# A two-layer transformer kernel: order of gathers, accumulations and index copies in the expert loop

### What does this kernel compute?

```python
x = hidden_states.reshape(-1, h)
probs = jax.nn.softmax(x @ gate_weight.T)
top_val, top_idx = lax.top_k(probs, TOP_K)              # TOP_K = 8
...                                                      # some experts are rerouted to similar ones
order = jnp.argsort(flat_e)
tok = order // TOP_K
xs = x[tok]
gu = lax.ragged_dot(xs, jnp.swapaxes(gate_up_proj, 1, 2), group_sizes)
gate, up = jnp.split(gu, 2, axis=-1)
hact = jax.nn.silu(gate) * up
y = lax.ragged_dot(hact, jnp.swapaxes(down_proj, 1, 2), group_sizes)
w = top_val.reshape(-1)[order]
out = jnp.zeros_like(x).at[tok].add(y * w[:, None])
```

### What was edited?

The gather now comes first in GpSimd's turn, and the accumulation of a tile is issued two turns behind its tile. VectorE copies the row numbers: the source rows (`st_tok`) beside the tile's weight column, the target rows (`st_dst`) just before the output product. On VectorE the weight column's copy now comes before the output product of the older tile. GpSimd's copies and additions are gone; it only waits, increments two semaphores and issues transfers. Two more columns of `slot_rows` exist as padding.

```diff
@@ -1162,40 +1159,33 @@
 
             @block.gpsimd
             def _(pool):
-                st = Steps(pool, pool_steps)
-                column = lambda t: slot_rows[:, t:t + 1] if isinstance(t, int) else slot_rows[:, bass.ds(t, 1)]
-
-                def add_rows(t, b):
-
-                    wait_tile(pool, y_out, 1, t)
-                    st.did(nc.gpsimd.tensor_copy(st_dst[:, b], column(t)))
-                    st.settle()
-                    st.did(nc.gpsimd.tensor_tensor(spare, neg_half[:], neg_half[:], ALU.add))
+                def add_rows(b):
+
                     nc.gpsimd.indirect_dma_start(out=x_sum[b], out_offset=bass.IndirectOffsetOnAxis(ap=st_dst[:, b], axis=0), in_=y[:, b],
                                                  in_offset=None, compute_op=ALU.add).then_inc(y_added[b], 16)
 
                 def turn(before, g, after):
 
                     if after is not None:
-                        t, b, half = after
-                        wait_tile(pool, x_in[b], 16, shift(half, -1))
+                        t, b, _ = after
                         wait_tile(pool, w_read, 1, shift(t, -2))
-                        st.did(nc.gpsimd.tensor_copy(st_tok[:, b], column(t)))
-                        st.settle()
-                        st.did(nc.gpsimd.tensor_tensor(spare, neg_half[:], neg_half[:], ALU.add))
                         wait_tile(pool, xT_mm, 1, shift(t, -2))
-                        st.settle()
-                        st.did(nc.gpsimd.tensor_tensor(spare, neg_half[:], neg_half[:], ALU.add))
+                        pool.sem_inc(slots_known, 1)
+                        slots = slot_rows[:, t:t + 1] if isinstance(t, int) and t < 2 else st_tok[:, b]
                         nc.gpsimd.indirect_dma_start(out=xg[:, b], out_offset=None, in_=h_moe,
-                                                     in_offset=bass.IndirectOffsetOnAxis(ap=st_tok[:, b], axis=0)).then_inc(x_in[b], 16)
+                                                     in_offset=bass.IndirectOffsetOnAxis(ap=slots, axis=0)).then_inc(x_in[b], 16)
                     if before is not None:
-                        t, b, half = before
-                        if not isinstance(t, int) or t:
-                            add_rows(shift(t, -1), 1 - b)
-                used = schedule(pool, turn, st, POOL_M)
+                        t, b, _ = before
+                        if not isinstance(t, int) or t >= 2:
+                            wait_tile(pool, y_out, 1, shift(t, -2))
+                            pool.sem_inc(rows_known, 1)
+                            add_rows(b)
+                used = schedule(pool, turn)
                 pairs = (used + 1) // 2
-                st.base, st.k = pairs * POOL_M + (st.first - 2 * POOL_M), 0
-                add_rows(pairs * 2 + -1, 1)
+                pool.wait_ge(y_out, pairs * 2)
+                pool.sem_inc(rows_known, 1)
+                for b in range(2):
+                    add_rows(b)
                 for b in range(2):
                     pool.wait_ge(y_added[b], pairs * 16)
 
@@ -1272,6 +1262,8 @@
                 def cols(x, n):
                     return x[:, n * COLS:n * COLS + COLS] if isinstance(n, int) else x[:, bass.ds(n * COLS, COLS)]
 
+                column = lambda t: slot_rows[:, t:t + 1] if isinstance(t, int) else slot_rows[:, bass.ds(t, 1)]
+
                 def finish_mod(n):
                     flat = mod[:, 1].rearrange("p j c -> p (j c)")
                     at = lambda j: cols(flat[:, j * C:(j + 1) * C], n)
@@ -1318,17 +1310,19 @@
                         wait_tile(dve, w_read, 1, t)
                         nc.vector.scalar_tensor_tensor(hidden[:, b], gate_act[:, b], row_w[:, b:b + 1], psum[2 + b][:, FI:2 * FI],
                                                        ALU.mult, ALU.mult).then_inc(hidden_done, 1)
-                    if before is not None:
-                        t, b, half = before
-                        wait_tile(dve, y_mm, 1, t, 2)
-                        wait_tile(dve, y_added[b], 16, shift(half, -1))
-                        nc.vector.tensor_tensor(y[:, b], psum[6 + b][:], mod[:, 0, 5], ALU.mult).then_inc(y_out, 1)
                     if after is not None:
                         t, b, half = after
                         e = dve.value_load(tile_expert[0:1, bass.ds(t, 1)], min_val=0, max_val=E - 1)
                         wait_tile(dve, x_in[b], 16, half)
                         wait_tile(dve, hidden_done, 1, shift(t, -2))
+                        nc.vector.tensor_copy(st_tok[:, b], column(shift(t, 2)))
                         nc.vector.tensor_copy(row_w[:, b:b + 1], xg[:, b, bass.ds(e + C, 1)]).then_inc(w_read, 1)
+                    if before is not None:
+                        t, b, half = before
+                        wait_tile(dve, y_mm, 1, t, 2)
+                        wait_tile(dve, y_added[b], 16, shift(half, -1))
+                        nc.vector.tensor_copy(st_dst[:, b], column(t))
+                        nc.vector.tensor_tensor(y[:, b], psum[6 + b][:], mod[:, 0, 5], ALU.mult).then_inc(y_out, 1)
                 def sure(turn):
                     with dve.Fori(1, NT) as i:
                         st.loop(i - 1, DVE_M)
```

More of the change, by code:

```diff
@@ L46 @@
 GN = GT * P
-POOL_M = 10
 DVE_M, DVE_W = 12, 9
@@ L152, in adaln_two_layers @@
         down_scale = sb("down_scale", [P, C])
-        slot_rows = sb("slot_rows", [P, SLOTS + 2], I32)
+        slot_rows = sb("slot_rows", [P, SLOTS + 4], I32)
         tile_expert = sb("tile_expert", [1, SLOTS + 2], I32)
@@ L1096, in adaln_two_layers @@
             st_tok, st_dst = cv(2, 1).bitcast(I32), cv(2, 1).bitcast(I32)
-            spare = cv(1)
             COLS = C // NT
@@ L1101, in adaln_two_layers @@
             (experts_ready, xT_mm, xT_out, gu_mm, gate_done, hidden_done, hT_mm, hT_out, y_mm, y_out,
-             pool_steps) = (psem("m_" + n) for n in
-                            ("experts_ready", "xT_mm", "xT_out", "gu_mm", "gate_done", "hidden_done",
-                             "hT_mm", "hT_out", "y_mm", "y_out", "pool_steps"))
+             ) = (psem("m_" + n) for n in
+                  ("experts_ready", "xT_mm", "xT_out", "gu_mm", "gate_done", "hidden_done", "hT_mm", "hT_out", "y_mm", "y_out"))
             dve_steps = psem("m_dve_steps")
@@ L1108, in adaln_two_layers @@
             y_added = [psem(f"m_y_added{b}") for b in range(2)]
-            w_read = psem("m_w_read")
+            w_read, slots_known, rows_known = psem("m_w_read"), psem("m_slots_known"), psem("m_rows_known")
             def schedule(eng, turn, steps=None, per=0, sure=None):
```

### What did one profiled run look like?

How to read it: one execution, slowest core, us unless ns; L and a number is a source line. 1 busy time by engine, 2 the same in 40 slices (tenths; PEclk the granted TensorE clock), 3 DMA queues, 4 the chain that set the end, 5 groups by cost and what they waited for, 6 DMA issues and landing times. The chain is left out here.

```text
span 2428.8 us, 39558 instructions
## 1 busy us (share of the span) xinstructions
PE 2095.5 (86%) x11188; PEld 1334.3 (55%) x11189; DVE 1001.0 (41%) x2920; ACT 742.7 (31%) x1747; POOL 894.6 (37%) x1464
## 2 busy tenths in 40 slices
PE   4799877888888898888888846999984999999998
PEld 2676544444444444444444423666652887878787
DVE  2467575232444321121122115676753444343432
ACT  0233244221212221121122103676772332322222
POOL 0234302554555565555555535444412101102000
PEclk7899889999999999999999967999997999999999
DMA  7213342676666776666667550000001122122220
GB/s 242 82 67 94 146 137 78 160 187 143 147 153 156 171 171 143 155 165 155 138 168 189 127 130 30 30 31 30 4 1 53 61 70 71 63 75 69 69 70 26
DMA packets 107128, 258.55 MB, mean 106 GB/s; under 512 B 25488, under 2 KB 29200, under 8 KB 106896
## 3 DMA queue, kind: packets, MB, share of 16 engines
q1 hardware_dynamic: 68240, 163.61, 20.6%
q0 software_dynamic: 35552, 88.63, 18.9%
q10 hardware_dynamic: 3232, 4.95, 0.6%
HBM read 196.55 MB, written 59.54 MB: 105 GB/s over the span
## 5 line engine op out<-in xcount | busy, mean ns | idle before, releaser
L1219 PE MATMUL bank<-arena 128*128 x1272 | 459.8, 506 | 22.4 <-issue 19.8
L1236 PE MATMUL bank<-arena 96*128 x632 | 329.7, 647 | 31.5 <-issue 30.7
L1219 PEld LDWEIGHTS bank<-arena 128*128 128x128 f32 x1272 | 237.2, 197 | 180.3 <-issue 58.1
L1174 POOL DMA_INDIRECT x_sum<-arena x158 | 251.3, 1591 | 52.1 <-issue 51.6
L1325 DVE TENSOR_TENSOR arena<-bank,mod 128x512 f32<-128x512 f32 x158 | 109.4, 692 | 388.5 <-PE bank L1236 388.5
L1927 PE MATMUL bank<-x_hi,w_hi 128*128 128x512 f32 x512 | 200.8, 392 | 6.0 <-DVE x_lo L2060 6.0
L1927 PE MATMUL bank<-x_hi,w_lo 128*128 128x512 f32 x512 | 199.4, 389 | 0.0
L1927 PE MATMUL bank<-x_lo,w_hi 128*128 128x512 f32 x512 | 199.3, 389 | 0.0
L1319 DVE SCALAR_TENSOR_TENSOR arena<-arena,bank 128x192 f32<-128x192 f32 x159 | 66.0, 415 | 299.2 <-ACT arena L1255 299.2
L1236 PEld LDWEIGHTS bank<-arena 96*128 96x128 f32 x632 | 111.3, 196 | 133.6 <-issue 132.9
L1189 POOL DMA_INDIRECT arena<-h_moe,arena x160 | 163.6, 1023 | 47.7 <-issue 47.6
(11 more groups left out here) (331 smaller groups left out, 3692.4 us busy)
## 6 DMA issues: line engine op xcount, KB each, us to landing
arena<-in_moe_up SPq DMA_DIRECT2D x64, 768.0 KB, 5.5
ffn_arena<-in_ffn_up SPq DMA_DIRECT2D x64, 512.0 KB, 3.3
arena<-in_moe_down SPq DMA_DIRECT2D x64, 384.0 KB, 6.9
arena<-in_L_wmod SPq DMA_DIRECT2D x12, 1024.0 KB, 6.9
x_sum<-route SPq DMA_DIRECT2D x18, 256.0 KB, 3.0
x_res<-in_L_attn_x SPq DMA_DIRECT2D x1, 4096.0 KB, 17.9
h_moe<-arena SPq DMA_DIRECT2D x16, 256.0 KB, 2.1
x_sum<-x_res SPq DMA_DIRECT2D x16, 256.0 KB, 2.5
```

The lines of the kernel that those rows point to most:

```text
L1174: nc.gpsimd.indirect_dma_start(out=x_sum[b], out_offset=bass.IndirectOffsetOnAxis(ap=st_dst[:, b], axis=0), in_=y[:, b], in_offset=None, c ...
L1219: mm = nc.tensor.matmul(psum[2 + b][:, 0:2 * FI], xgT[:, b, k], up_ring[:, bass.ds((e % RING) * UPW + k * 2 * FI, 2 * FI)], start=(k == 0) ...
L1236: mm = nc.tensor.matmul(psum[6 + b][:], hiddenT[:, b, n], down_ring[:, bass.ds((e % RING) * DOWNW + n * C, C)], start=(n == 0), stop=(n == 1))
```

### How fast was the old version?

| what | value |
| --- | --- |
| median time (3 runs) | 2424.2 us (2418.14 to 2429.67) |
| profiled execution | 2430.61 us, span 2428.8 us |
| busy PE / DVE / ACT / POOL | 2095.5 / 1001.0 / 742.7 / 894.6 us |
| PE busy, clock, DMA share, 800 to 900 us | 91.00 us of 100, 1.00, 0.70 |
| the same, 1100 to 1200 us | 80.74 us of 100, 0.93, 0.64 |

### What was predicted before the run?

The tensor engine, with one wait for gathered rows, bounds the expert loop, then 5.55 us a turn. Most of 84.7 us of waits plus some of the remaining 52 us, 100 us together, gives 2325 us, range 2290 to 2375 us.

### Faster or slower?

Run time went down by 6.2%.

| | before | after |
| --- | --- | --- |
| median time | 2422.65 us (4 runs, 2418.14 to 2429.67) | 2271.45 us (4 runs, 2270.88 to 2277.97) |
| ratio, 95% interval | | 0.938 (0.9351 to 0.9409) |
| profiled execution, span | 2428.8 us | 2270.1 us |
| first to last transposes of the expert loop | 397.5 to 1416.5: 1019.0 us | 395.2 to 1258.4: 863.2 us |
| a turn (159 of them) | 6.41 us | 5.43 us |

What follows compares the result with a forecast made beforehand.

Steps and rivals of the forecast that it cites:

- late gathers: In the expert loop, gathers refilling the row buffer were issued 7 us after the transposes, so rows landed late.
- 84.7 us of waiting: Tensor engine idle before the row transposes until gathered rows landed, 84.7 us; most of it was to go.
- the prediction's own count: Expert loop: 6.41 us a turn against 5.55 us when nothing is late, 0.86 us a turn, 137 us in all.
- about 1 us after the transposes: On GpSimd, the gather, issued ahead of the accumulation, could leave about 1 us after the transposes, against 7 us.
- trip of 5.55 us: Gather issue to its transposes took 5.55 us in the sample; about 10 us would be available after the change.
- the remaining 52 us: Rest of the loop's 137 us gap beside the 84.7 us; some goes, as fewer stops lose less clock.
- I take 100 us together: Total gain in the expert loop: most of the 84.7 us of waits and some of the remaining 52 us.
- The term beside the waits: Part of the 100 us from the remaining 52 us: a tensor engine that stops less also loses less clock.
- 5.55 us a turn: Tensor engine's limit in the expert loop after the change, read from one gate/up group to the next.
- gap of 137 us: Expert loop's 0.86 us a turn above a turn with nothing late, 137 us in all.
- The slower way: In-order VectorE: a late gather holds up output product and accumulation; two instructions cost 0.3 us a turn, 2472 us; slower 0.04.

### Why the direction was right and the size was not

The main cause of the 151 us: the change lets the gather of a tile's rows leave 2.71 us after the transposes that free its buffer, instead of 7.05 us (medians; this distance is called the lag), because it no longer stands behind the output product and the accumulation. Its rows then arrive before the tensor engine needs them even when a load of expert weights shares the DMA engines. Putting one wait back ahead of the gather in the changed kernel, which made it leave 7.63 us after, took the time to 2471.4 us, with 2429.1 us for the kernel before in the same group of runs. The new order alone, with GpSimd's copies and additions kept, took 2301.9 us; the copies moved to VectorE alone, in the old order, 2390.9 us. The times follow the lag:

| kernel | gather after the transposes, median us | waits for rows in the loop, us | loop, us | time, us |
| --- | --- | --- | --- | --- |
| the change | 2.71 | 0 | 863.2 | 2271.5 |
| new order alone | 2.88 | 18.2 | 885.7 | 2301.9 |
| copies alone | 6.19 | 55.4 | 981.8 | 2390.9 |
| the change with GpSimd's old order | 6.20 | 52.3 | 978.0 | 2395.5 |
| before | 7.05 | 76.3 | 1019.0 | 2422.7 |
| the change with a late gather | 7.63 | 102.3 | 1061.1 | 2471.4 |

(The first wait, 8.3 to 8.6 us in each kernel, is left out of the third column. The loop runs from the first to the last transposes, in the profiled execution; the time is the median of the runs.)

Point by point:

- That the late gathers were the cost, and that an earlier issue would end most of the 84.7 us of waiting, was right: 76.3 us went, and the one wait left is that for the first tile. That wait of 8.35 us lies ahead of the first transposes, outside the 1019.0 us of the loop, so beside the waits there were 137 - 76.3 = 60.7 us to gain by the prediction's own count, not 52.
- That the gather would leave about 1 us after the transposes, with about 10 us for a trip of 5.55 us, was too easy. It leaves 2.71 us after, and from issue to transposes there are 8.1 us in the median. The trip of 5.55 us was one sample. In the trace of before, gathers land 3.5 to 7.9 us after issue, and the long trips go with weight loads: 45 of the 46 waits had one beside them. With 60 of the 64 weight loads left out, the kernel before took 2305.8 us instead of 2434.5 in the same group of runs. The Trainium skill, page "DMA: Bandwidth & Descriptors", section "Issuing engines are not separate DMA queues", says that transfers started by different engines run on the same 16 DMA engines and interleave; this pair of runs agrees. The margin is small: with a lag of 2.88 us, 22 gathers still came late, after trips of 7.8 to 8.9 us, and in the change the tensor engine's loads for the transposes still waited for rows for 8.5 us inside the loop, hidden behind its matmuls.
- The step that failed is the size of the sum: "most of the 84.7 us goes, and some of the remaining 52 us ... I take 100 us together". The loop lost 155.8 us. The term beside the waits, some 15 to 25 us in that sum, measured 79.6 us: 60.2 us of busy time and 19.4 us of gaps. Two things make it up. First, a wait costs more than its own length. With 60 of the 64 weight loads left out, the loop of the kernel before fell by 123.2 us, to 895.8 us, and its waits by 74.0 us, to 2.3 us: the tensor engine was also busy for 48.6 us less (888.0 to 839.5), at a granted clock of 1.00 instead of 0.96. That is 1.66 us of loop for each us of wait; counted from the same 895.8 us and 2.3 us, the other three kernels of the table with more than 50 us of waits give 1.62 to 1.65. The traced wait of 1.69 us, followed by matmuls at half clock (0.50, that is 1.2 GHz), cost 3.6 us by an estimate from its rows. The Trainium skill, page "TensorE: Matmul & The Clock Gate", section "HAM oscillation — how this bites in real kernels", describes a loop in which each wait for a transfer leaves the next matmuls throttled. The rows at 1062 to 1065 us agree for that wait, but not each wait did so here: past the first 6 us of the loop the clock was at 0.50 in 19 stretches before, with 46 waits, and in none after the change. Second, the old order costs time even where the tensor engine hardly waits: without the weight loads its waits were 2.3 us and its clock 1.00, and yet the loop was 32.6 us longer than that of the change with its loads (863.2 us) and 44.7 us longer than without them (851.1 us). The rows came just in time. The tensor engine's loads for the transposes waited for them for 40.1 us, the first tile's wait included, and gaps of 20.4 us stood before the down matmuls, against 4.3 us after the change.
- The limit of "5.55 us a turn" was not one. It was a single turn of the old order: after the change the turns past the first take between 4.96 and 6.25 us, 5.43 us in the mean of 159. So the gap of 137 us, which the prediction took as the most there was, was itself too small.
- The slower way, VectorE held up in its order and two more instructions a turn (2472 us), did not come about. Each copy takes 0.15 us, so the 0.3 us a turn was right as their length, but VectorE's busy time in the loop rose from 279.1 to 304.5 us while the loop became shorter. A slower end did exist, by another way: a gather only 0.6 us later than that of before gave 2471 us.

Still open: the new order alone and the whole change have nearly the same lag (2.88 and 2.71 us) and 30 us between them. In both, 51 gathers leave within 2 us after a weight load; in the first, 22 of these came late, in the second none. Whether the 0.17 us decide who is first at the DMA engines, or GpSimd's own instructions do something else, was not tried.

### What carries over to other kernels?

Price a wait of the tensor engine by what follows it as well: look up in the trace how long the next groups take after a wait and when nothing was late, and add the difference. Look at the engine's operand loads too: rows that arrive just in time cost gaps without a counted wait. For a double-buffered transfer, measure the lag from the event that frees the buffer to the issue; it is spent from the time that the trip has, and the trip to plan for is the longest beside other large transfers, not the median. Do not read a loop's floor from one turn: take the mean of many, and remember that a turn of the old order holds the old order's own small gaps.

### What did the runs show of the hardware that was not expected?

- A wait of only 1.69 us, with a gap of 0.37 us behind it, was followed by about 3 us at half clock, which set in some 2 us after the engine had begun to work again (1062 against 1059.87 us).
- The same gather of 128 rows took 3.5 to 7.9 us to land in one trace. The weight loads also took longer when the loop ran faster: 8.3 us from issue to landing in the median after, 5.5 us before, with the DMA share of the loop at 0.78 and 0.66. With 60 of the 64 weight loads left out, the changed kernel was 12 us faster.
- A gather that leaves 0.58 us later (7.63 against 7.05 us) had 26 us more of waits and a loop that was 42 us longer (1061.1 against 1019.0 us).
